# Attention kernel: bodies of 1,024 tokens with one run of scores and one of weighed values

## The edit

A body becomes 8 tiles, 1,024 tokens, and there are 128. The scores of a body are one run that fills all 512 columns of the four banks; the weighed values of the body before are written into columns 0 to 263 of the same banks, so each waits for VectorE to have read the other. All four kinds of projection are made one body ahead, queries and keys with 512-column matmuls, one kind and 512 tokens per group. TensorE's order alternates transposes (now into two banks by turns) and projections; its loop holds two bodies. The x_hi and x_lo buffers are two instead of four (the same bytes), the weighing lags one body instead of two, VectorE normalizes between the cast and the subtraction that split x, and GpSimd moves values in two halves around the residual add. In the profile of before, line 220 holds the scores, 241 the weighing, 232 the transposes, 196 to 198 and 209 to 211 the projections. Outside TensorE's part the diff shows only what stands after the change; the lines that it replaces are in the kernel above.

```diff
-TILES = 4
+TILES = 8
 HALF = 2
+GROUPS = TILES // HALF
 BANK = 512
 TOK = TILES * P
-HTOK = HALF * P
+GTOK = HALF * P
+QTOK = BANK
 VW = D + 1
-O_AT = TILES * F
 RING = 4
+PAIR = 2
...
+        qk = sb("qk", [P, 2, TOK])
+
+        vr = [sb(f"vr{n}", [P, 4, GROUPS, HALF, PAIRS, VW]) for n in range(RING)]
+        v_diag = [sb(f"v_diag{n}", [P, SEQS, GROUPS, HALF, PAIRS, 2, VW]) for n in range(2)]
         row_max = sb("row_max", [P, HEADS * TILES])
         shifted = [sb(f"shifted{n}", [P, TILES, HEADS, F]) for n in range(2)]
+        probs_t = sb("probs_t", [P, GROUPS, HALF * PAIRS, P])
         inv_sum = sb("inv_sum", [P, TILES, HEADS])
         attn = sb("attn", [P, 2, TILES, HEADS, D])
 
 
         ps_so = banks("ps_so", HEADS)
+        ps_qk, ps_vr = banks("ps_qk"), banks("ps_vr")
+        ps_pt = [banks(f"ps_pt{n}") for n in range(2)]
 
...
+            def add_residual(i, n):
+                pool.wait_ge(attn_ready, i + 1)
+                if has(i - 2):
+                    pool.wait_ge(y_stored[n % 2], dma_count(i - 2, n, 1))
+                for b in range(2):
+                    tiles, groups = slice(b * TILES // 2, (b + 1) * TILES // 2), slice(b * GROUPS // 2, (b + 1) * GROUPS // 2)
+                    nc.gpsimd.tensor_tensor(
+                        y[:, n % 2, tiles].rearrange("k u (p j d) -> k j (u p) d", j=2, d=D),
+                        attn[:, n % 2, tiles].rearrange("k u (p j) d -> k j (u p) d", j=2),
+                        vr[n][:, 2:4, groups, :, :, 0:D].rearrange("k j a t p d -> k j (a t p) d"),
+                        ALU.add).then_inc(sum_ready, 1)
+
+            def move_values(i, n, b):
+                groups = slice(b * GROUPS // 2, (b + 1) * GROUPS // 2)
+                pool.wait_ge(vr_ready, upto(i, b * 2 + 1))
+                if has(i - 2):
+                    pool.wait_ge(o_done, i - 1)
+                if b == 1 and has(i - 2):
+                    pool.wait_ge(sum_ready, halves(i - 2, 1))
+                for j in range(2):
+                    for m, seq in enumerate((1 - j, j)):
+                        nc.gpsimd.tensor_copy(
+                            v_diag[n % 2][j * F:(j + 1) * F, seq, groups, :, :, j].rearrange("k a t p d -> k (a t p) d"),
+                            vr[n][seq * F:(seq + 1) * F, j, groups].rearrange("k a t p d -> k (a t p) d"),
+                        ).then_inc(v_moved, 1)
+                        if m == 0 or j == 1:
+                            pool.wait_ge(v_moved, i * 8 + b * 4 + j * 2 + m + 1)
+
             def step(i, n):
+                if has(i + 1):
+                    move_values(i + 1, (n + 1) % RING, 0)
+                if has(i - 1):
+                    add_residual(i - 1, (n + 3) % RING)
+                if has(i + 1):
+                    move_values(i + 1, (n + 1) % RING, 1)
 
...
         def _(pe):
-            def project_qk(i, n, a):
+            def project_qk(i, n, m, g):
                 pe.wait_ge(xlo_ready, i + 1)
-                if a == 1 or has(i - 1):
-                    pe.wait_ge(qk_ready, halves(i, a) - 1)
-                tok = slice(a * HTOK, (a + 1) * HTOK)
-                for w in range(2):
-                    ps = ps_qk[:, w * HTOK:(w + 1) * HTOK]
-                    nc.tensor.matmul(ps, w_hi[:, w, :], x_hi[n][:, tok], start=True, stop=False)
-                    nc.tensor.matmul(ps, w_lo[:, w, :], x_hi[n][:, tok], start=False, stop=False)
-                    last = nc.tensor.matmul(ps, w_hi[:, w, :], x_lo[n][:, tok], start=False, stop=True)
-                last.then_inc(qk_done, 1)
+                if m + g > 0 or has(i - 1):
+                    pe.wait_ge(qk_ready, upto(i, m * 2 + g) - 1)
+                tok = slice(g * QTOK, (g + 1) * QTOK)
+                nc.tensor.matmul(ps_qk[:, :], w_hi[:, m, :], x_hi[n % PAIR][:, tok], start=True, stop=False)
+                nc.tensor.matmul(ps_qk[:, :], w_lo[:, m, :], x_hi[n % PAIR][:, tok], start=False, stop=False)
+                nc.tensor.matmul(ps_qk[:, :], w_hi[:, m, :], x_lo[n % PAIR][:, tok], start=False,
+                                 stop=True).then_inc(qk_done, 1)
 
             def project_vr(i, n, a):
-                if a == 1 or has(i - 1):
-                    pe.wait_ge(vr_ready, halves(i, a) - 1)
+                if a > 0 or has(i - 1):
+                    pe.wait_ge(vr_ready, upto(i, a) - 1)
                 w_vr_hi = w_hi[:, 2:4, :].rearrange("p w c -> p (w c)")
                 w_vr_lo = w_lo[:, 2:4, :].rearrange("p w c -> p (w c)")
                 for t in range(HALF):
                     ps = ps_vr[:, t * 2 * COLS:(t + 1) * 2 * COLS]
                     tok = slice((a * HALF + t) * P, (a * HALF + t + 1) * P)
-                    nc.tensor.matmul(ps, x_hi[n][:, tok], w_vr_hi, start=True, stop=False)
-                    nc.tensor.matmul(ps, x_hi[n][:, tok], w_vr_lo, start=False, stop=False)
-                    last = nc.tensor.matmul(ps, x_lo[n][:, tok], w_vr_hi, start=False, stop=True)
+                    nc.tensor.matmul(ps, x_hi[n % PAIR][:, tok], w_vr_hi, start=True, stop=False)
+                    nc.tensor.matmul(ps, x_hi[n % PAIR][:, tok], w_vr_lo, start=False, stop=False)
+                    last = nc.tensor.matmul(ps, x_lo[n % PAIR][:, tok], w_vr_hi, start=False, stop=True)
                 last.then_inc(vr_done, 1)
 
-            def score(i, a):
-                for u in range(a * HALF, (a + 1) * HALF):
+            def score(i):
+                for u in range(TILES):
                     for s in range(SEQS):
                         for h in range(HEADS):
-                            b = u % HALF * SEQS + s
                             rows, at = slice(h * D, (h + 1) * D), h * BANK + u * F
-                            last = nc.tensor.matmul(
-                                ps_so[s * F:(s + 1) * F, at:at + F], qk[rows, a, 0, b * F:(b + 1) * F],
-                                qk[rows, a, 1, b * F:(b + 1) * F], start=True, stop=True)
-                return last
+                            tok = slice((u * SEQS + s) * F, (u * SEQS + s + 1) * F)
+                            last = nc.tensor.matmul(ps_so[s * F:(s + 1) * F, at:at + F], qk[rows, 0, tok],
+                                                    qk[rows, 1, tok], start=True, stop=True)
+                last.then_inc(s_done, 1)
 
             def transpose_shifted(i, n, a):
-                if a == 1 or has(i - 1):
-                    pe.wait_ge(pt_ready, halves(i, a) - 1)
+                if a >= 2 or has(i - 1):
+                    pe.wait_ge(pt_ready, upto(i, a) - 2)
                 for t in range(HALF):
                     for p in range(PAIRS):
                         c = t * PAIRS + p
                         pair = shifted[n % 2][:, a * HALF + t, p * 2:p * 2 + 2, :].rearrange("q j f -> q (j f)")
-                        last = nc.tensor.transpose(ps_pt[:, c * P:(c + 1) * P], pair, ident[:, :])
+                        last = nc.tensor.transpose(ps_pt[a % 2][:, c * P:(c + 1) * P], pair, ident[:, :])
                 last.then_inc(pt_done, 1)
 
             def weigh_values(i, n):
-                for a in range(2):
+                for a in range(GROUPS):
                     for t in range(HALF):
                         for p in range(PAIRS):
                             for s in range(SEQS):
-                                at = (a * HALF + t) * BANK + O_AT + p * 2 * VW
+                                at = a * BANK + (t * PAIRS + p) * 2 * VW
                                 last = nc.tensor.matmul(
                                     ps_so[s * F:(s + 1) * F, at:at + 2 * VW],
                                     probs_t[:, a, t * PAIRS + p, s * F:(s + 1) * F],
@@ -246,86 +253,103 @@
 
             def step(i, n):
                 if has(i):
+                    if has(i - 2):
+                        pe.wait_ge(attn_ready, i - 1)
                     if has(i - 1):
                         pe.wait_ge(shifted_ready, i)
-                    if has(i - 3):
-                        pe.wait_ge(attn_ready, i - 2)
-                    pe.wait_ge(qk_ready, halves(i, 0))
-                    score(i, 0)
-                if has(i - 2):
-                    pe.wait_ge(pt_ready, halves(i - 2, 1))
-                    pe.wait_ge(v_moved, (i - 2) * 4 + 4)
-                    if not has(i):
-                        pe.wait_ge(shifted_ready, N)
-                        pe.wait_ge(attn_ready, i - 2)
-                    weigh_values(i - 2, n)
-                if has(i):
-                    pe.wait_ge(qk_ready, halves(i, 1))
-                    score(i, 1).then_inc(s_done, 1)
-                if has(i - 1):
-                    pe.wait_ge(shifted_ready, i)
+                    pe.wait_ge(qk_ready, upto(i, 3))
+                    score(i)
+                else:
+                    pe.wait_ge(shifted_ready, N)
+                    pe.wait_ge(attn_ready, i - 1)
+                if has(i - 1):
                     transpose_shifted(i - 1, n + 1, 0)
```

(179 more changed lines are left out.)

25 lines of the change are left out of this document (7 added, 18 removed).

## The computation

```python
q, k, v = split_heads(x @ W_query), split_heads(x @ W_key), split_heads(x @ W_value)
scores = einsum('hbqd,hbkd->hbqk', q, k)
attn = softmax(scores, axis=-1)
out = einsum('hbqk,hbkd->hbqd', attn, v)
out = out.transpose(1, 2, 0, 3).reshape(B, 64, 128) + x @ W_res
return relu(out)
```

## Baseline

| what | value |
|---|---|
| time, median of 3 runs | 1512.87 us (1512.80 to 1513.39) |
| profiled execution: its own time, its span | 1513.46 us, 1511.7 us |
| granted TensorE clock, mean | 0.999 |
| TensorE matmuls (PE) busy | 1493.1 us (99%), 32768 instructions |
| TensorE weight loads (PEld) busy | 1405.2 us (93%) |
| VectorE (DVE) busy | 1390.5 us (92%), 1793 instructions |
| ScalarE (ACT) busy | 1044.5 us (69%) |
| GpSimd (POOL) busy | 872.2 us (58%) |
| HBM traffic | 89 GB/s over the span |
| chain that ended last | PE 98% of the span |

### Its profile

The page is one execution under the profiler, slowest core; times in us unless marked ns, Lnnn a source line. Parts: engine busy times, 40 slices in busy tenths (PEclk is TensorE's granted clock), DMA queues, the critical chain, the costliest instruction groups (busy, mean ns, idle before and its releaser), DMA issues.

```text
span 1511.7 us, 77248 instructions
## 1 busy us (share of the span) xinstructions
PE 1493.1 (99%) x32768; PEld 1405.2 (93%) x32768; DVE 1390.5 (92%) x1793; ACT 1044.5 (69%) x1794; POOL 872.2 (58%) x1548
## 2 busy tenths in 40 slices
PE   7999999999999999999999999999999999999997
PEld 6999999999999999999999999999999999999997
DVE  6999999999999999999999999999999999999996
ACT  4677777777777777777777777777777777777775
POOL 3555555555555555555555555555555555555555
PEclk9999999999999999999999999999999999999999
DMA  3444444444444444444444444444444444444443
GB/s 59 98 85 96 85 96 86 96 86 95 86 96 85 96 85 96 85 96 85 96 86 96 86 96 85 96 86 95 86 96 85 96 85 96 85 96 85 96 86 77
DMA packets 677302, 135.36 MB, mean 90 GB/s; under 512 B 545888, under 2 KB 677216, under 8 KB 677216
## 3 DMA queue, kind: packets, MB, share of 16 engines
q1 hardware_dynamic: 675840, 134.30, 42.9%
q10 hardware_dynamic: 1376, 0.26, 0.1%
HBM read 67.37 MB, written 67.11 MB: 89 GB/s over the span
## 4 chain that ended last, share of the span: by engine, by line
PE 98%; issue 0%; POOL 0%; DVE 0%; ACTq 0%; DMA 0%; ACT 0%; POOLq 0%
PE ps_so L241 18%; PE ps_pt L232 17%; PE ps_so L220 14%; PE ps_qk L198 8%; PE ps_qk L196 8%; PE ps_vr L209 8%; PE ps_qk L197 8%; PE ps_vr L210 8%; PE ps_vr L211 8%; POOL y L154 0%; DMA w_raw<-in_L_rec_W_res_dram 0%; ACTq L334 0%; POOL v_diag L167 0%; DVE row_max L364 0%; ACTq L331 0%
## 5 line engine op out<-in xcount | busy, mean ns | idle before, releaser
L154 POOL TENSOR_TENSOR y<-attn,vr 128x256 f32<-128x256 f32 x512 | 387.4, 779 | 532.4 <-DVE attn L379 512.7
L167 POOL COPY v_diag<-vr 64x264 f32<-64x264 f32 x1024 | 478.7, 467 | 102.9 <-POOL y L154 39.9
L311 ACT ACTIVATE probs_t<-ps_pt 128x512 f32<-128x512 f32 x512 | 307.0, 600 | 160.2 <-PE ps_pt L232 160.1
L364 DVE TENSOR_REDUCE row_max<-ps_so 128x16 f32<-128x1024 f32 x256 | 313.5, 1225 | 69.7 <-PE ps_so L220 69.7
L298 ACT COPY vr<-ps_vr 128x512 f32<-128x512 f32 x512 | 300.6, 587 | 67.3 <-PE ps_vr L211 1.1
L196 PE MATMUL ps_qk<-x_hi,w_hi 128*128 128x256 f32 x1024 | 331.3, 323 | 10.5 <-DVE x_lo L355 9.7
L291 ACT COPY qk<-ps_qk 128x512 f32<-128x512 f32 x512 | 300.6, 587 | 56.6 <-PE ps_qk L198 9.0
L232 PE MATMUL ps_pt<-ident,shifted 128*128 128x128 f32 x2048 | 321.4, 280 | 0.8 <-ACT probs_t L311 0.8
L369 DVE TENSOR_TENSOR shifted<-ps_so,row_max 128x1024 f32<-128x1024 f32 x256 | 313.5, 1224 | 8.8
L241 PE MATMUL ps_so<-v_diag,probs_t 128*64 128x66 f32 x8192 | 296.2, 225 | 1.4 <-DVE attn L379 0.7
L198 PE MATMUL ps_qk<-x_lo,w_hi 128*128 128x256 f32 x1024 | 292.0, 285 | 0.0
(11 more groups left out here) (20 smaller groups left out, 1527.2 us busy)
## 6 DMA issues: line engine op xcount, KB each, us to landing
x_in<-in_r_x_dram SPq DMA_DIRECT2D x1024, 64.0 KB, 2.2
out_dram<-y SPq DMA_DIRECT2D x256, 256.0 KB, 2.5
w_raw<-in_L_rec_W_query_dram ACTq DMA_DIRECT2D x1, 64.0 KB, 2.2
w_raw<-in_L_rec_W_key_dram ACTq DMA_DIRECT2D x1, 64.0 KB, 2.7
w_raw<-in_L_rec_W_value_dram ACTq DMA_DIRECT2D x2, 32.0 KB, 2.7
w_raw<-in_L_rec_W_res_dram ACTq DMA_DIRECT2D x2, 32.0 KB, 2.7
```

Source lines behind the costliest of these rows:

```text
L154: nc.gpsimd.tensor_tensor(y[:, n % 2, a * HALF:(a + 1) * HALF].rearrange("k t (p j d) -> k j (t p) d", j=2, d=D), attn[:, n % 2, a * HALF: ...
L167: nc.gpsimd.tensor_copy(v_diag[n % 2][j * F:(j + 1) * F, seq, :, :, :, j].rearrange("k a t p d -> k a (t p) d"), vr[n][seq * F:(seq + 1) * ...
L364: nc.vector.reduce_max(row_max[:, :].rearrange("q (h u) -> q h u", h=HEADS), scores, AX_X).then_inc(max_ready, 1)
```

## Forecast, written ahead of the run

TensorE was taken as the bound: 11.62 us per 1,024 tokens, less 0.45 and 0.15, plus 0.05 of waits, gives 11.07 us; 128 bodies are 1,417 us, plus 30 us of ends 1,447 us, range 1,424 to 1,482.

## Measured

The kernel needs nearly the same time, 0.19% less.

The changed kernel takes 1510.5 us (median of 20) against 1513.15 us before: ratio 0.9981, 95% interval 0.9974 to 0.9988. That is faster by 0.2%, which is clear of the noise but next to nothing, and 63 us above the forecast of 1,447 us. One of the 20 executions of the changed kernel took 2737 us and is left out of the ratio.

What follows compares the result with a forecast made beforehand.

Steps and rivals of the forecast that it cites:

- VectorE did keep up: Condition on the body: VectorE, busy 10.86 us for 1,024 tokens, falls to 9.8 us, some 10.6 us with gaps and waits.
- Waits inside the order: Allowance in the body for TensorE waiting where ScalarE serves it group by group: 0.05 us, making 11.07 us.
- Fewer handovers: Groups behind scores are 0.15 us dearer; four such handovers per 1,024 tokens become one, taking 0.45 us off.
- a weighing that does not shrink: Slower case for the weighing, 1.09 us behind scores before: without shrinking, a body takes 11.37 us and the kernel 1,485 us.
- Wider matmuls: Query and key projections become 12 matmuls of 512 columns instead of 24 of 256; a tenth fixed, saving 0.15 us.
- The ends: First loads, fills, first projections and the last add, clip and store become longer: 30 us instead of 25.

## Review

### Why the prediction was wrong

The forecast was faster by 66 us, 1,447 us, with a body of 1,024 tokens down from 11.62 to 11.07 us and ends 5 us longer. The kernel became 2.7 us faster, and the body fell only to 11.51 us. The main cause is in the body, 0.44 us above the forecast: a wait for a PSUM bank that the new order of groups creates, and passages between the small matmuls and the full array that became fewer but dearer. The direction was right, the size a twenty-fifth of the forecast. TensorE did stay the bound, and VectorE did keep up: it was busy for 9.16 us a body, where 9.8 had been reckoned. Three terms of the body and the one of the ends were off.

**Waits inside the order: 0.05 us allowed, 0.25 us found.** This step and the next failed by about the same amount, some 0.2 us a body each. The change puts one group between any two groups of one PSUM bank, and the prediction took that, with a small allowance, as enough. Behind the weighing come a group of values and residual, one of queries and keys, and again one of values and residual in the bank of the first. The one between them is 0.70 us of TensorE's work. The bank comes back 0.84 us after the first group's issue has ended: ScalarE starts 0.2 us later, copies for 0.59 us, and the signal comes back in 0.05 us; that makes 0.14 us of waiting, and the restart, with the second matmul 0.22 us behind the first instead of 0.12, the rest. The first matmul took 0.37 us instead of 0.12. With only that group written into a transpose bank that is idle by then, the body fell from 11.51 to 11.31 us and the kernel to 1484.4 us (ratio to before 0.9803, 0.9786 to 0.9819), so this wait alone held back 26 us. That is still just above the forecast's range, whose upper end was 1,482 us.

**Fewer handovers: 0.45 us predicted, 0.28 us found.** The step was that only a group behind scores is dearer, by 0.15 us, so that four such handovers become one. With every run of scores done twice in a row the body grew by 1.36 us, with every weighing run twice by 1.89 us, so that is the price of 64 score products and of 32 weighing products without a passage. What is over is passage between the runs of small matmuls (the trace shows them as 32x64 for scores and 128x64 for the weighing) and the full array (128x128, all the rest). After the change there are four passages a body: 0.16 us into the scores, 0.15 us from them to the transposes, 0.13 us into the weighing although a projection precedes it, 0.19 us from it to the next projection, together 0.63 us. Before there were eight in 1,024 tokens. Scores and weighing took 3.86 us there and the transposes behind scores 2 x 0.15 us more than others; if the products cost the same as in the changed kernel, which no run of the old order checks, the passages were 3.86 - 1.36 - 1.89 + 2 x 0.15 = 0.91 us. So half of the passages went, but not half of the cost: 0.11 us each before, 0.16 us each after. The weighing moved from between two runs of scores to between two projections, and together with the first projection behind it takes 2.02 + 0.19 = 2.21 us, where it took 2 x 1.09 = 2.18 us. The whole gain of this part is in the scores and the transposes. The forecast had named this case, a weighing that does not shrink, with a body of 11.37 us and 1,485 us; it came true, and the measured body lies another 0.14 us above that. With the run of scores of the changed kernel cut in two, by four transposes between its halves, the body grew by 0.37 us and the kernel to 1556.8 us (ratio to before 1.0285, 1.0268 to 1.0302). The second half had no wait for data ahead of it in the code, nor had the second half of the weighing when that was cut in two, and both kept the fixed cost of a run, so it is no wait for data. That it is the shape of the matmuls which costs is not shown by itself: in the small runs each product is also two instructions. Between transposes and projections, both 128x128, there was no surcharge.

The Trainium skill, TensorEngine Tiling (Array Packing), section Key Properties, states that "Changing tiling mode (not just tile) drains the TensorE". The traces agree in that each passage between a small shape and the full array cost 0.13 to 0.20 us in the changed order; a drain as such is no row of them.

**Wider matmuls: 0.15 us predicted, 0.06 to 0.08 us found.** The step was that a tenth of each query and key matmul of 256 columns is fixed, and is saved when two become one of 512. In the chain 256 columns take 0.119 us and 512 take 0.233 us, so the cost is nearly all columns. With only the queries and keys put back to 256 columns the body grew from 11.51 to 11.59 us.

Body: 0.20 + 0.17 + 0.08 = 0.45 us of the 0.44 us between 11.07 and 11.51; times 128 these are 56 us.

**The ends: 5 us longer predicted, 9.5 us found.** The ends are what the span holds beyond all bodies at the steady pace: 23.5 us before, 33.0 us after. The row maxima before and after (count; shortest, median and longest in ns; start of the first and of the last in us):

```profile
L364 DVE TENSOR_REDUCE row_max<-ps_so x256: 1212/1225/1226, 15.3 to 1497.3; 128x16 f32<-128x1024 f32 x128
L388 DVE TENSOR_REDUCE row_max<-ps_so x128: 2291/2292/2292, 23.4 to 1482.8; 128x32 f32<-128x2048 f32 x128
```

The first one starts at 23.4 us, before at 15.3 us, and 23.9 us follow the start of the last one, before 14.4. (The two differences come to more than 9.5 us: with 127 steps between 128 maxima these stretches hold one body too, which is 5.7 us longer than before, and the changed kernel's first step is 3.1 us shorter than a body.) Behind the last scores TensorE stood 2.34 us while VectorE finished its 2.29 us pass over the scores of twice the size, and the granted clock went down to the lower of its two levels (0.50, 1.2 GHz), where it stayed from 1487 to 1490 us. The weighing behind the pause (line 248) and the windows of the changed kernel (columns: stretch, us, busy us and instructions of TensorE's matmuls and weight loads, VectorE, ScalarE and GpSimd, granted clock, DMA share, GB/s):

```profile
1487.49 3.32 PE L248 MATMUL ps_so<-v_diag,probs_t 128*64 128x66 f32 x64 [2.34 <-DVE shifted L393]
1482.00:1487.00 5.00, 2.90 (x84) 2.28 (x74) 4.20 (x2) 3.12 (x5) 2.66 (x5) 0.97 0.02 3
1487.00:1492.00 5.00, 3.32 (x64) 3.21 (x64) 1.50 (x3) 0.00 (x0) 0.00 (x0) 0.69 0.36 108
1486.00:1487.00 1.00, 0.00 (x0) 0.00 (x0) 1.00 (x1) 0.73 (x1) 0.00 (x0) 0.87 0.00 0
1488.00:1489.00 1.00, 1.00 (x24) 1.00 (x22) 0.00 (x0) 0.00 (x0) 0.00 (x0) 0.50 0.95 289
```

At a mean granted clock of 0.69 (of the full 2.4 GHz) the weighing in that stretch took 3.32 us, where its timeline entries in the steady part show 2.09. No run changed the ends alone, so how their 9.5 us divide is read from the traces and not tested.

So what came out is a steady gain of 14.5 us, against 9.5 us of longer ends in the profiled spans. The profiled execution of the changed kernel took 1508.5 us, 2 us under its median; by the medians, with the same bodies, the ends grew by 12 us, an estimate (from 1513.15 - 1488.2 = 25 us to 1510.5 - 1473.7 = 37 us), which leaves the 2.7 us measured. Of the 63 us between forecast and result, 56 are the body and some 7 the ends. The gain is small because the order of the groups adds a wait for a bank that costs 26 us, and because passages became fewer but dearer, which took back 0.17 us a body, 22 us, of what had been forecast. Once that wait was out the kernel took 1484.4 us, 29 us less than before the change.

### What to carry to other kernels

"Not adjacent" is no measure for groups that share a PSUM bank. Add up the whole way of the bank (signal, the copying engine's queue, its copy, signal back; here 0.84 us behind the last issue) and compare it with the work that lies between, for each pair in the order, the last and the first of the loop too; where it is longer, look for a bank that idles at that point. When counting what fewer runs of small matmuls save, double a run to get the price of its products, and charge the remainder to both ways, in and out, behind projections as well as behind scores (in and out came to 0.31 us for the scores here and 0.32 us for the weighing). And larger bodies make fill and drain longer: here that took back 9.5 us in the profiled spans, two thirds of the steady gain of 14.5 us.

### What was not expected of the hardware

- The projection behind 32x64 scores took 0.43 us for its first matmul of 512 columns, 0.23 us elsewhere; behind the 128x64 weighing 0.31 us for 256 columns, 0.12 us elsewhere, and with the weighing cut in two 0.34 us for 512 columns. Behind 128x128 transposes it had no such surcharge (0.12 us).
- A passage between the two small shapes seems cheaper than one with the full array on one side (0.13 to 0.20 us): the old order's 0.42, 1.09 and 0.42 us hold 0.68 + 0.95 = 1.63 us of products at the changed kernel's prices, which leaves 0.30 us for three passages; if the one from the projections into the scores is 0.16 us, as after the change, the two small ones share 0.14 us. That is worked out, not measured by itself.
- 512 columns of fp32r cost 0.233 us and 256 cost 0.119 us back to back at a granted clock of 1.00. The Trainium skill, TensorE: Matmul & The Clock Gate, section "Wait — 56ns, not 53.3ns?", states N / 2.4 GHz and about 2.5 ns from start to start of back-to-back matmuls of N columns, which makes 0.216 us and, by an estimate from the same formula, 0.109 us. The measurement decides here: both are 8 to 9% above it.
- Pauses of TensorE of 2 to 3 us near the ends were followed by a lower granted clock. In the changed kernel it stood 2.34 us behind the last scores, and the clock was 0.50 from 1487 to 1490 us; the kernel before had no pause over 0.76 us in its last bodies and kept 1.00 until all its matmuls were done. With queries and keys put back to 256 columns it was 0.50 from 1505 to 1515 us. That run's 16 us over the changed kernel are 10 us of body and some 6 us of ends.
- Some of these pauses have no wait that the profile shows: with every run of scores done twice TensorE stood 2.75 us in the middle of a run of scores in one of the first bodies (start, us, instruction, idle before), and the steps concerned took 16 us instead of 12.87. Their cause is open.

```profile
37.44 1.72 PE L228 MATMUL ps_so<-qk 32*64 32x64 f32 x109 [2.75 <-issue]
```
